# Second attention of a transformer kernel: token add at the end of its step, moments re-spread, value copy ahead of the routed rows

**Profile.** How to read it: one execution, slowest core, us unless ns; L and a number is a source line. 1 busy time by engine, 2 the same in 40 slices (tenths; PEclk the granted TensorE clock), 3 DMA queues, 4 the chain that set the end, 5 groups by cost and what they waited for, 6 DMA issues and landing times.

```text
span 1062.0 us, 22075 instructions
## 1 busy us (share of the span) xinstructions
PE 832.1 (78%) x6254; PEld 583.9 (55%) x6254; DVE 625.7 (59%) x2330; ACT 478.2 (45%) x1130; POOL 433.1 (41%) x509
## 2 busy tenths in 40 slices
PE   3897777876539999944899989888999629999940
PEld 1564454554329999842455455454544229999930
DVE  3565655553425556544778675787864335566557
ACT  3465554544203333312477565666745403333324
POOL 2004323323544455441335454455212315666643
PEclk9999999988559999975799796999965659999975
DMA  7444344331146777734443343434320146777654
GB/s 216 117 100 121 84 106 112 96 85 33 43 141 215 221 225 225 220 99 113 121 122 111 87 125 94 122 93 129 92 61 20 38 140 220 225 230 227 212 170 134
DMA packets 111634, 141.89 MB, mean 134 GB/s; under 512 B 14912, under 2 KB 90560, under 8 KB 108992
## 3 DMA queue, kind: packets, MB, share of 16 engines
q1 hardware_dynamic: 102224, 121.10, 40.1%
q0 software_dynamic: 9088, 18.89, 5.4%
q10 hardware_dynamic: 256, 1.08, 0.4%
HBM read 102.88 MB, written 36.66 MB: 131 GB/s over the span
## 4 chain that ended last, share of the span: by engine, by line
PE 54%; issue 14%; DVE 13%; ACT 5%; DMA 5%; POOL 3%; SPq 3%; another core or an unknown queue 2%; DVEq 0%; ACTq 0%; POOLq 0%
PE attn L1345 14%; PE score L1336 6%; PE max L1336 6%; PE max L666 5%; PE attn L700 5%; PE score L642 5%; DVE mx L929 3%; PE misc L766 2%; PE misc L736 2%; PE misc L708 2%; POOL xs L1203 2%; DMA qst<-scr 2%; PE attn L1327 1%; PE misc L757 1%
## 5 line engine op out<-in xcount | busy, mean ns | idle before, releaser
L929 DVE TENSOR_REDUCE mx<-max 128x2 f32<-128x512 f32 x352 | 238.9, 683 | 158.6 <-PE max L666 111.6
L429 ACT ACTIVATE prob<-score 128x512 f32<-128x512 f32 x352 | 205.0, 599 | 149.9 <-PE score L642 136.3
L1428 POOL DMA_INDIRECT ys<-yt,idw x156 | 150.2, 963 | 158.8 <-DVE yt L1399 115.8
L338 POOL TENSOR_TENSOR rstd<-rstd,halfm 128x2 f32<-128x2 f32 (+1 forms) x65 | 51.3, 790 | 361.0 <-DVE rstd L331 360.8
L666 PE MATMUL max<-kst,qst 72*128 72x256 bf16 (+2 forms) x768 | 153.5, 293 | 12.1 <-DMA qst<-scr 6.0
L1345 PE MATMUL attn<-wsl,prob 128*128 128x128 f32 x1248 | 157.4, 278 | 2.2 <-DVE prob L1410 2.0
L1345 PEld LDWEIGHTS attn<-wsl,prob 128*128 128x128 f32 x1248 | 148.2, 193 | 5.4 <-DVE prob L1410 4.1
L642 PE MATMUL score<-qst,kst 74*128 74x256 bf16 (+2 forms) x768 | 150.5, 289 | 0.9 <-ACT prob L429 0.6
L1203 POOL DMA_INDIRECT xs<-row,index x128 | 126.5, 989 | 47.1 <-issue 28.6
L1364 ACT ACTIVATE prob<-score,wsl 128x256 f32<-128x256 f32 x78 | 36.9, 473 | 226.7 <-PE score L1336 185.2
L700 PE MATMUL attn<-prob,vaug 128*32 128x256 f32 (+1 forms) x1536 | 130.7, 416 | 2.7 <-DVE lg L989 2.3
(11 more groups left out here) (138 smaller groups left out, 1195.0 us busy)
## 6 DMA issues: line engine op xcount, KB each, us to landing
wsl<-in_wall SPq DMA_DIRECT2D x78, 578.0 KB
scr<-parts SPq DMA_DIRECT2D x32, 384.0 KB, 2.6
qst<-scr SPq DMA_DIRECT2D x64, 192.0 KB
xt<-xs SPq DMA_DIRECT2D x78, 132.0 KB
kst<-scr SPq DMA_DIRECT2D x16, 576.0 KB
row<-row SPq DMA_DIRECT2D x32, 128.0 KB
yg<-ys SPq DMA_DIRECT2D x32, 128.0 KB, 2.5
kst<-scr SPq DMA_DIRECT2D x16, 192.0 KB
```

The lines of the kernel that those rows point to most:

```text
L338: nc.gpsimd.tensor_tensor(rstd[:, which, slot, :, 1], rstd[:, which, slot, :, 0], half, ALU.pow)\
L429: nc.scalar.activation(prob[:, g % 2, k, :], pS[(g * NB + k) % 2][:, :], ACT.Exp)\
L929: nc.vector.tensor_reduce(mx[:, sl[4], a:a + 2 * n - 1:2], pM[(g * NB + k) % 2][:, :].rearrange("p (h w) -> p h w", h=n), axis=AX.X, op=AL ...
L1428: nc.gpsimd.indirect_dma_start(out=ys, out_offset=bass.IndirectOffsetOnAxis(ap=idw[:, k, c, 0:1].bitcast(U32), axis=0), in_=yt[:, k, c, :] ...
```

**Starting point.**

- time, median of 3 runs: 1052.43 us (1051.16 to 1071.72)
- the profiled execution's own time: 1063.85 us
- span of that profile: 1062.0 us
- PE busy: 832.1 us (78%)
- PEld (weight loads, over PE): 583.9 us (55%)
- DVE busy: 625.7 us (59%)
- ACT busy: 478.2 us (45%)
- POOL busy: 433.1 us (41%)

**Task.**

```python
x = x + attn_a(_layernorm(x), ...)    # 8 heads of 16, causal, then a projection
x = x + ffn(_layernorm(x), ...)       # 8 experts, the best 2 of each token
x = x + attn_b(_layernorm(x), Wq, Wk, Wv)
x = x + ffn(_layernorm(x), ...)       # the same experts again

def attn_b(x, Wq, Wk, Wv):            # 16 heads of 8, not causal, no projection
    q, k, v = (x @ Wq.T), (x @ Wk.T), (x @ Wv.T)      # split into heads
    energy = jnp.einsum('nhqd,nhkd->nhqk', q, k)
    attn = jax.nn.softmax(energy / jnp.sqrt(jnp.float32(hd)), axis=3)
    return jnp.einsum('nhql,nhld->nhqd', attn, v)     # heads side by side

def ffn(tgt, Wr, br, W1, b1, W2, b2, gamma, beta):
    logits = jnp.einsum('bsd,ed->bse', tgt, Wr) + br
    top_v, top_i = jax.lax.top_k(logits, 2)
    top_w = jax.nn.softmax(top_v, axis=-1)
    ...                                # relu(tgt W1 + b1) W2 + b2 of the two experts, weighted
    return _layer_norm(tgt + tgt2, gamma, beta)
```

**Patch.** On VectorE, in the second attention alone, the add of `on` to the tokens moves from the third place of the step after to the end of the step that makes `on`. Its wait is the same, with the batch of the output stage in place of that of the route stage. The three parts of the moments move up by one to three maxima, the bias (`t_stats(3)`) from behind `maxima(1, 2)` to behind `maxima(1, 0)`. `shift(1)` moves ahead of `send_to`, and each of `send_to(0)` to `send_to(3)` moves back a place or so among the maxima. On ScalarE, the copy of the values stands ahead of the normalised rows. No instruction is added or taken away.

```diff
--- before.py
+++ after.py
@@ -520,8 +520,8 @@
                     exp(EXPS, 0, 0)
                     part(0)
                     exp(EXPS, 0, 1)
+                    values()
                     experts_input()
-                    values()
                     exp(EXPS, 0, 2)
                     part(1)
                     exp(EXPS, 0, 3)
@@ -1069,15 +1069,15 @@
 
                 def x_ready():
 
-                    if TNS not in on_:
+                    if OUT not in on_:
                         return
                     if li:
-                        dve.wait_ge("on_done", B + (b[TNS] + 1) * 2)
-                        more = on[:, sl[TNS], :, :]
+                        dve.wait_ge("on_done", B + (b[OUT] + 1) * 2)
+                        more = on[:, sl[OUT], :, :]
                     else:
                         dve.wait_ge("pr_ps", V[OUT])
                         more = misc(li, "pr", T).rearrange("p (c d) -> p c d", c=QC)
-                    nc.vector.tensor_tensor(x[:, tok(b[TNS]), :], x[:, tok(b[TNS]), :], more, ALU.add)\
+                    nc.vector.tensor_tensor(x[:, tok(b[OUT]), :], x[:, tok(b[OUT]), :], more, ALU.add)\
                         .then_inc(s_("x_ready"), 1)
 
                 def t_stats(i):
@@ -1125,24 +1125,23 @@
                 else:
                     maxima(0, 0)
                     shift(0)
+                    shift(1)
+                    t_stats(0)
+                    maxima(0, 1)
+                    t_stats(1)
                     send_to(0)
-                    shift(1)
-                    maxima(0, 1)
+                    maxima(0, 2)
+                    t_stats(2)
                     send_to(1)
-                    x_ready()
-                    maxima(0, 2)
+                    maxima(0, 3)
                     send_to(2)
-                    t_stats(0)
-                    maxima(0, 3)
-                    t_stats(1)
+                    maxima(1, 0)
                     send_to(3)
-                    maxima(1, 0)
-                    t_stats(2)
+                    t_stats(3)
+                    maxima(1, 1)
                     send_to(4)
-                    maxima(1, 1)
                     norms(-1)
                     maxima(1, 2)
-                    t_stats(3)
                     maxima(1, 3)
                     maxima(2, 0)
                     norms(0)
@@ -1168,6 +1167,7 @@
                     maxima(3, 2)
                     normed(1)
                     maxima(3, 3)
+                    x_ready()
             def with_setup(s, m, on_):
                 step(s, m, on_)
                 if li == 0 and s == 1:
```

**Effect.** The edit cost 4.4% of the run time.

The changed kernel took 1107.03 us (median of 10 runs, 1094.0 to 1114.11), the kernel before 1062.36 us in the runs beside it: a ratio of 1.0442 (95% interval 1.0383 to 1.0501). The ratio compares the fast runs of each kernel alone, those within 1.5% of its fastest, so it is not exactly the quotient of the two medians. The change made the kernel about 4.4% slower. The forecast was 1037 us, from the 1052 us that three runs had given for the kernel before.

What follows compares the result with a forecast made beforehand. The prediction took TensorE to set the pace in the second attention, with a stop each step before the routed tokens' transpose. It summed 14 - 5 + 6 = 15 us, from 1052 to 1037 us, range 1020 to 1051 us.

Steps and rivals of the forecast that it cites:

- The stop at the transpose of the routed rows goes: Second attention: TensorE's wait there for ScalarE's value copy, about 16 us in all, was to lose 14 us.
- The early maxima cost 5 us: VectorE's add and moments ahead of the early maxima delay TensorE's maximum matmuls: 0.3 us a step over 16 steps.
- The clock gives 6 us back: Second attention: shorter TensorE stops avoid part of the clock's fall from 2.4 to 1.2 GHz, gaining 6 us.
- The way to the slower side that the prediction named: VectorE's add and moments delay first and negated maxima by more than the removed stop, low clock oftener: about 1059 us.

**Why the prediction was wrong.**

**The main cause.** GpSimd scatters the routed rows to memory in four parts each step, and while it does so TensorE's results reach the other engines late: VectorE read the logits 1.76 to 1.94 us after the last scatter began, wherever the logits matmuls stood. The change brought the two apart. It computed the scatter index one maximum later on VectorE, so that GpSimd, which had not waited for the index before, waited 42.5 us for it in 9 instances of 520 to 800 us (18.1 us in 10 with the index computation alone put back). The logits no longer had a stop ahead of them either. In a step before, the last scatter began 0.14 us after the logits (683.89 against 683.75); in a step after, 1.55 us after them (653.30 against 651.75). With the index computation alone put back it began 0.31 us ahead of them (703.62 against 703.93), so the index made most of that distance. TensorE now stopped for 2.3 us once a step in place of two shorter stops of 1.3 and 0.9 us, its clock fell to 1.2 GHz in step after step (granted clock 0.69 in place of 0.88 over 540 to 800 us), and a step took 27.1 us in place of 19.3. The kernel went from 1062.36 to 1107.03 us. With the scatters left out of both kernels the same change gained 3.8% (1016.69 against 1057.07 us), and with 20 useless matmuls in the stop the changed kernel kept 2.4 GHz from 540 to 800 us and took 0.9817 of the time of the kernel before.

**The stop at the transpose of the routed rows goes: right.** The prediction took 14 us for it. The wait for the value copy fell from 12.8 us to nothing, and what is left at that transpose is one wait of 0.2 us. The saving did not reach the end of the step: the stop ahead of the output transposes, next in TensorE's order, grew from 5.0 us in 7 instances to 18.4 us in 9 in 520 to 800 us. The two places together cost about as much idle time as before, 18.6 us in ten steps against 17.8 us in twelve.

**The early maxima cost 5 us: of the right size, and beside the point.** The prediction charged this for the token add and the moments that now stand ahead of the first maxima. The waits of TensorE's weight loads for VectorE's maxima went from 28.9 us over 58 instances to 32.9 us over 47 (520 to 800 us), and without the scatters from 29.8 over 64 to 38.4 over 81. The cost was not measured by itself. The sum with the saved stop was: without the scatters a step at the high clock is 0.55 us shorter with the change (17.7 against 18.2 us), some 9 us over 16 steps, as 14 less 5 says.

**The clock gives 6 us back: the step that failed.** It was called the least certain term, and its sign was wrong: of the 11 steps in the middle of the second attention nine took over 24 us, mostly at the low clock, where two had before, and the 11 together took 270.6 us in place of 219.1. The prediction asked which stop the change shortens, and took for granted that no other grows. One stop of 2.3 us was worse than stops of 1.3 and 0.9 us in the same step. The run with matmuls in the stop shows that the price is the clock: the same hold, a step of 20.4 us in place of 27.1. Without the scatters the term has the sign that was forecast, as the changed kernel then kept 2.4 GHz from 540 to 780 us while the kernel before had a mean clock of 0.94. The Trainium skill, "TensorE: Matmul & The Clock Gate", section "HAM oscillation — how this bites in real kernels", tells of a loop in which a wait that returns each time drops the clock each time. This trace agrees that the drop returns with the stop: some 18 us at 0.50 behind it in a step of 27.1 us.

**What the prediction left out.** It has no term for the move of the index computation, and so put its cost at nothing. This move made the loss: with only that part put back, and the token add, the moments and the value copy left as changed, the ratio fell from 1.0442 to 1.0005. With only the value copy put back behind the rows it stayed at 1.0395. The warning was in the trace before: VectorE waited 13.1 us in 10 instances for the logits in 520 to 780 us, up to 1.7 us each, though the four matmuls are shown as taking 0.6 us.

**The way to the slower side that the prediction named** was the delayed first maxima, with 1059 us. The side was right, and the low clock did come oftener, but not by the early add: undoing the index move alone, with the early add and moments left in, removed the loss.

**What stays open.** The scatters make the hold, since it moved when they moved and went when they went. Whether it is their issue on GpSimd or their traffic that holds TensorE's results was not separated. With the scatters moved to the end of GpSimd's step the time did not fall (ratio 1.033), as they then held up the id copy and with it TensorE for up to 4.5 us; so that run shows the place of the hold and not its price. Nor was it found why the kernel with the index put back only equals the one before; what is seen there is a clock of 0.80 over 540 to 800 us and 9.3 us of stops ahead of the output transposes. The changed kernel was not run on the chips of these runs, and its ratio is taken to be the same there; with the value copy put back it was 1.0395.

**What to carry to other kernels.**

When a change removes a stop, ask what the engines will now reach sooner, and look for the wait that was hidden behind it; in a loop the next one may be the longer. Where TensorE's results seem late for their matmuls, look at what GpSimd issues at that time, and keep the index of a scatter as early, or the results that others need as far from it, as the order allows. Judge a stop by the clock in the windows behind it as well as by its length: matmuls of no use, put into the stop, tell the two apart.

**What the runs showed of the hardware that was not expected.**

- Results of TensorE can be held for several readers at once while GpSimd issues indirect DMAs. In the changed kernel the logits matmuls are shown from 651.75, and VectorE and ScalarE resumed at 655.06 and 655.14; with the scatters moved, ScalarE waited 4.37 us at another place and resumed 2.14 us after the last one began, while VectorE had resumed 1.89 us after the third; without scatters VectorE waited 0.25 us for the logits. TensorE still started matmuls at its usual pace in the hold (20 in 2.34 us).
- The profile calls such a wait remote, or puts it down to a matmul shown as long done. The Trainium skill, "Perfetto Trace Analysis", section "Tensor Engine Instruction (MATMUL, LD_WEIGHTS)", says that a matmul's end in the profile is an estimate and that its semaphore is updated only once PSUM has acknowledged the bytes. The rows here agree: a score product shown as ended at 652.81 released ScalarE at 655.14.
- More work can be less time: 2.3 us of useless matmuls a step took the ratio to the kernel before from 1.0442 to 0.9817, 6% less.
- About the same idle time can cost differently: 17.8 us of TensorE's stops at two places of the step, in pieces of up to 1.4 us (520 to 800 us) went with a mean clock of 0.88 over 540 to 800 us, and 18.6 us in pieces of up to 2.4 us with 0.69.
